# First stage of a transformer layer rebuilt as one pipeline over 128-token tiles

## The chip, the cores and the metric

The kernel runs on all 8 cores of one Trainium2 chip, in two dies of four cores. The cores do not talk to each other: each works out its own share of the tokens from its own copy of the inputs. The metric is the device time of the slowest core in microseconds (us). Engines are named as in the profile: PE is the matrix engine (PEld its weight loads), DVE the vector engine, ACT the scalar engine, POOL the engine that issues the converting DMAs, SP the engine that issues the plain ones.

## The reference, cut to what matters

One layer with pre-norm, attention and a mixture of eight gated feed-forward groups, batch 4, 2048 tokens, width 2048:

```python
def _layernorm(x, axis=-1, eps=1e-5):
    m = jnp.mean(x, axis=axis, keepdims=True)
    v = jnp.var(x, axis=axis, keepdims=True)
    return (x - m) / jnp.sqrt(v + eps)
# attention: 16 query heads, 4 key/value heads, head size 128
q = (x @ Wq).reshape(B, T, 16, 128).transpose(0, 2, 1, 3)
k = (x @ Wk).reshape(B, T, 4, 128).transpose(0, 2, 1, 3)
v = (x @ Wv).reshape(B, T, 4, 128).transpose(0, 2, 1, 3)
q = _apply_rope(q, cos, sin); k = _apply_rope(k, cos, sin)
# causal softmax with ALiBi, times v, times Wo
x = x + attn(_layernorm(x), ...)
x = x + ffn(_layernorm(x), ...)     # 8 groups of gate, up and down projections
```

Two cores share one batch element. Each needs the normalised input, keys and values of all its 2048 tokens (16 tiles of 128), and queries, attention, and feed-forward for its own 1024.

## The kernel before, in words

Each engine has one list of instructions, written by hand in program order (`p.emit`, `p.inc`), and waits on counting semaphores (`p.wait`). There is no planner: an instruction whose wait is not fulfilled holds everything behind it on the same engine. DMAs go out on two queues, SP's (plain) and POOL's (these read f32 and write bf16).

The first stage, from line 287 to 576, has four steps, one after the other.

- **Norm and transpose** (the loop over `tt`, 16 tiles). Each tile comes in as two halves of 1024 columns (`XL`, 4 slots). ACT sums a half (line 338), DVE squares and sums it (line 344), DVE makes mean and variance in five one-column instructions (lines 349 to 361), ACT takes logarithm and exponential for the reciprocal root (366, 369), DVE scales each half in f32 (382), PE transposes it as eight f32 blocks (392) and ACT copies the result out as bf16 into `XLN` (401), which holds the normalised input with the width on the partitions. The sixteen constant tables go out on SP's queue before the first tile, and DVE, ACT and PE wait for the last of them.
- **Keys** (the first loop over `c`, 4 heads). A slab of `Wk` comes through POOL into one of two `WKV` slots; 64 matmuls of 512 columns (line 436) fill two PSUM buffers; then in two halves ACT copies (454), PE rotates with `JROT` (459), and DVE multiplies by cosine, by sine, and adds (466, 469, 472) into `KT`. The next head's matmuls wait for that last addition.
- **Values** (the second loop over `c`). 64 matmuls (line 491), DVE copies out (503, 504), PE transposes back to token-major in f32 (511), DVE copies into `VTOK` (519).
- **Queries** (the loop over `h`, 16 heads). `Wq` slabs in two `WSL` slots, 32 matmuls (line 542), copy (557), rotation (562), products and sum (569, 572, 575). The first two slabs are asked for once the transposes are done, so they are in place long before the queries begin.

Then follow attention (`build_p2`, from line 645), output projection, second norm and routing (`build_p3`, from 798), and the feed-forward (`build_p4`, from 1072). The issue of all DMAs is line 182.

Of the kernel before, what the change touches and what calls it, by code (L numbers as in the profile page):

```python
# [16 lines left out]
F32 = mybir.dt.float32  # L17
BF16 = mybir.dt.bfloat16
# [46 lines left out]
def _f32(a):  # L65
    return np.ascontiguousarray(a, dtype=np.float32)


def stage_host(inputs):
# [10 lines left out]
    for jp in range(64):  # L80
# [3 lines left out]
        "Wq": _f32(inputs["L0_attn_Wq"]), "Wk": _f32(inputs["L0_attn_Wk"]),  # L84
        "Wv": _f32(inputs["L0_attn_Wv"]), "Wo": _f32(inputs["L0_attn_Wo"]),
# [104 lines left out]
def build(taps=(), upto=4, sub=99):  # L190
# [6 lines left out]
    din("Wq", (D, D), F32); din("Wk", (D, 512), F32); din("Wv", (D, 512), F32)  # L197
# [89 lines left out]
    for s_, d_ in [(IDNBF, dr["IDN_BF"]), (IDNF, dr["IDN_F32"]), (JROT, dr["JROT"]),  # L287
                   (ONESBF, dr["ONES_BF"]), (ONESF, dr["ONES_F32"]),
                   (ONESROW[0:1, :], dr["ones_row"]),
                   (ALIBIK, dr["alibi_k"]), (CLAMPK, dr["clampk"]),  # L290
                   (IOTA64[0:64, :], dr["iota64"]),
                   (SGRP[0:64, :], dr["Sgrp"]), (GMASK[0:64, :], dr["Gmask"]),
                   (SG8[0:64, :], dr["Sg8"]),
                   (COS2K, dr["COS2_K"]), (SIN2K, dr["SIN2_K"]),
                   (COS2Q, dr["COS2_Q"]), (SIN2Q, dr["SIN2_Q"])]:
        ld_const = p.dma("sy", s_, d_)
    wl_inv = p.dma("gp", INVF[0:1, 0:64], dr["inv_flat"])

# [6 lines left out]
    cEPS = 62

    def scr(col):
        return SCR[:, col:col + 1]

    ldc = p.cnt["LD"]  # L310
    p.wait("ve", "LD", ldc)
    p.wait("se", "LD", ldc)
    p.wait("te", "LD", ldc)
    p.emit("ve", lambda v: v.memset(SCR[:, 62:63], EPS))
    prev_ve_tok = [0, 0, 0, 0]
    prev_sq_tok = [0, 0, 0, 0]
    prev_rtok = [0, 0, 0, 0]
    prev_nv_tok = [0, 0]
    tpose_done = []
    evac_done = []  # L320
    last_norm_te = 0
    for tt in range(16):
        par = tt % 4
        def scr(col, par=None, _S=SCR):
            return _S[:, col:col + 1]
        def scrp(col, par):
            return SCR[:, 12 * par + col:12 * par + col + 1]
        for hc in (0, 1):
            slot = (tt * 2 + hc) % 4
            p.wait("sy", "VE", ve_xl_free[slot])  # L330
            p.wait("sy", "SE", se_xl_free[slot])
            xld.append((f"LX{slot}", p.dma("sy", XL[slot], x_r[tt, hc], sem=f"LX{slot}")))
        for hc in (0, 1):
            slot = (tt * 2 + hc) % 4
            p.wait("se", *xld[tt * 2 + hc])
            p.wait("se", "VE", prev_ve_tok[par])
            p.wait("se", "SE", prev_sq_tok[par])
            rtok = p.inc("se", lambda s_, sl=slot, par=par, c=(cS0, cS1)[hc]: s_.activation(
                HJUNK, XL[sl], AF.Copy, accum_out=scrp(c, par)), "SE")
            prev_sq_tok[par] = rtok  # L340
            p.wait("ve", *xld[tt * 2 + hc])
            p.wait("ve", "VE", prev_rtok[par])
            sq_tok = p.inc("ve", lambda v, sl=slot, par=par, c=(cQ0, cQ1)[hc]:
                v.scalar_tensor_tensor(
                    out=VJUNK, in0=XL[sl], scalar=1.0, in1=XL[sl],
                    op0=ALU.mult, op1=ALU.mult, accum_out=scrp(c, par)), "VE")
            prev_rtok[par] = sq_tok
        p.wait("ve", "SE", rtok)
        t1 = p.inc("ve", lambda v, par=par: v.tensor_tensor(
            out=scrp(cSUM, par), in0=scrp(cS0, par), in1=scrp(cS1, par), op=ALU.add), "VE")  # L350
        p.wait("ve", "VE", sq_tok)
        t2 = p.inc("ve", lambda v, par=par: v.tensor_tensor(
            out=scrp(cSQ, par), in0=scrp(cQ0, par), in1=scrp(cQ1, par), op=ALU.add), "VE")
        p.wait("ve", "VE", t1)
        t3 = p.inc("ve", lambda v, par=par: v.tensor_scalar(out=scrp(cM, par), in0=scrp(cSUM, par),
                   scalar1=1.0 / D, scalar2=None, op0=ALU.mult), "VE")
        p.wait("ve", "VE", t3)
        t4 = p.inc("ve", lambda v, par=par: v.tensor_scalar(out=scrp(cMSQ, par), in0=scrp(cM, par),
                   scalar1=scrp(cM, par), scalar2=None, op0=ALU.mult), "VE")
        p.wait("ve", "VE", t4)  # L360
        ve_tok = p.inc("ve", lambda v, par=par: v.scalar_tensor_tensor(
            out=scrp(cVAR, par), in0=scrp(cSQ, par), scalar=1.0 / D, in1=scrp(cMSQ, par),
            op0=ALU.mult, op1=ALU.subtract), "VE")
        prev_ve_tok[par] = ve_tok
        p.wait("se", "VE", ve_tok)
        s1 = p.inc("se", lambda s_, par=par: s_.activation(scrp(cTMP, par), scrp(cVAR, par), AF.Ln,
                   bias=scr(cEPS)), "SE")
        p.wait("se", "SE", s1)
        se_tok = p.inc("se", lambda s_, par=par: s_.activation(scrp(cR, par), scrp(cTMP, par), AF.Exp,
                       scale=-0.5), "SE")  # L370
        p.wait("ve", "SE", se_tok)
        ve_tok = p.inc("ve", lambda v, par=par: v.tensor_scalar(
            out=scrp(cNMR, par), in0=scrp(cM, par), scalar1=scrp(cR, par), scalar2=-1.0,
            op0=ALU.mult, op1=ALU.mult), "VE")
        p.wait("ve", "VE", ve_tok)
        p.wait("se", "VE", ve_tok)
        for hc in (0, 1):
            slot = (tt * 2 + hc) % 4
            se_xl_free[slot] = se_tok
            p.wait("ve", "TE", te_norm_free[par % 2])  # L380
            p.wait("ve", "VE", prev_nv_tok[par % 2])
            nv_tok = p.inc("ve", lambda v, sl=slot, par=par: v.tensor_scalar(  # L382
                out=XLNORMP[par % 2], in0=XL[sl], scalar1=scrp(cR, par), scalar2=scrp(cNMR, par),
                op0=ALU.mult, op1=ALU.add), "VE")
            prev_nv_tok[par % 2] = nv_tok
            ve_xl_free[slot] = nv_tok
            p.wait("te", "VE", nv_tok)
            ps = PS[2 + hc]
            if len(evac_done) >= 2:
                p.wait("te", "SE", evac_done[-2])  # L390
            for j in range(8):
                fn = (lambda t_, j=j, ps=ps, par=par: nc.tensor.transpose(  # L392
                    ps[:, j * 128:(j + 1) * 128],
                    XLNORMP[par % 2][:, j * 128:(j + 1) * 128], IDNF))
                if j == 7:
                    te_norm_free[par % 2] = p.inc("te", fn, "TE")
                else:
                    p.emit("te", fn)
            p.wait("ve", "TE", te_norm_free[par % 2])
            p.wait("se", "TE", te_norm_free[par % 2])  # L400
            ev = p.inc("se", lambda s_, ps=ps, hc=hc, tt=tt: s_.copy(
                out=XLN.rearrange("p (hh q) -> p hh q", q=2048)[:, hc * 8:hc * 8 + 8,
                    tt * 128:(tt + 1) * 128],
                in_=ps.rearrange("p (a b) -> p a b", b=128)), "SE")
            evac_done.append(ev)
# [932 lines left out]
```

How the kernel before makes its waits and increments, by code:

```python
    def inc(self, eng, fn, sem, n=1):  # L165
        self.cnt[sem] += n
        h = self.sem[sem]
        self.ops[eng].append(lambda e, fn=fn, h=h, n=n: fn(e).then_inc(h, n))
        return self.cnt[sem]
# [1 line left out]
    def wait(self, eng, sem, val):  # L171
        if val <= 0:
            return
        h = self.sem[sem]
        self.ops[eng].append(lambda e, h=h, v=val: e.wait_ge(h, v))
```

## Time and profile before

| what | value |
|---|---|
| median of 3 runs | 3483.87 us (3472.26 to 3488.24) |
| profiled execution, slowest core (core 2), span | 3483.0 us |
| what lies around the span, against the median | 0.9 us |
| spans of the 8 cores in it | 3459.6 to 3483.0 us |
| PE busy | 2939.4 us, 84% of the span |
| DVE busy | 1045.2 us, 30% |
| ACT busy | 432.8 us, 12% |

The page gives no other time of the profiled execution than its span; it lies 0.9 us under the median of the timed runs, and the two are used as one. In the views below times are microseconds unless marked ns. In a view of stretches each engine's figure is its busy time, (x) its instructions, PEclk the clock that PE was granted as a share of 2.4 GHz, then the mean share of the 16 DMA engines and the bytes that they moved. A group of instructions reads: line, engine, operation, output and inputs, count, then busy time and mean ns of one. A timeline row reads: start, duration, engine, line, and in brackets the idle time before it with what ended it. For a run of matmuls the duration goes from the first start to the last end.

### The profile page before, as it was taken

How to read it: one execution, taken by the hardware profiler on the slowest of the kernel's cores; microseconds unless marked ns; L12 is line 12 of the kernel's file. 1: busy time of each engine (PE TensorE's matmuls, PEld its weight loads, DVE VectorE, ACT ScalarE, POOL GpSimd, SP SyncE). 2: the span in 40 equal slices, each digit the busy share in tenths (PEclk: the TensorE clock that was granted, in tenths of full speed). 3: DMA queues.
4: the chain of work that ended last, by engine and by line, in shares of the span. 5: the costliest groups of instructions: out<-in, count | busy, mean ns of one | idle time of the engine just before them, and what ended most of it. 6: DMA issues, size and time to landing. Idle time of an engine off the chain costs nothing.

```text
span 3483.0 us, 33988 instructions; the slowest of 8 cores (3459.6 to 3483.0 us)
## 1 busy us (share of the span) xinstructions
PE 2939.4 (84%) x12367; PEld 1317.6 (38%) x12602; DVE 1045.2 (30%) x1358; ACT 432.8 (12%) x663; POOL 385.3 (11%) x350
## 2 busy tenths in 40 slices
PE   2356787788765997899999999999999999999986
PEld 1222332122233456343443443443443433434434
DVE  2433134433452125313214114123123123133123
ACT  2320011233453110000000000000000000000000
POOL 0000010000000100111111111111111111111110
PEclk9998897555786995899999999999999999999997
DMA  5312264000002620787676676776775876776744
GB/s 130 88 36 25 19 60 46 1 1 13 1 1 85 67 24 5 69 80 68 65 73 67 67 78 59 69 77 63 73 73 55 81 71 60 73 74 63 76 46 122
DMA packets 640647, 200.52 MB, mean 58 GB/s; under 512 B 632027, under 2 KB 632540, under 8 KB 639206
## 3 DMA queue, kind: packets, MB, share of 16 engines
q0 software_dynamic: 628208, 159.67, 47.6%
q1 hardware_dynamic: 12278, 38.67, 3.8%
q8 instruction: 105, 1.72, 0.2%
q14 instruction: 56, 0.46, 0.1%
HBM read 349.57 MB, written 8.39 MB: 103 GB/s over the span
## 4 chain that ended last, share of the span: by engine, by line
PE 73%; DMA 9%; DVE 8%; issue 5%; ACT 4%; DVEq 0%; SPq 0%; ACTq 0%; POOLq 0%
PE PS L1215 17%; PE PS L1209 17%; PE PS L1260 13%; DMA AR<-downT 6%; PE PS L542 3%; DVE AR L779 3%; PE PS L768 3%; PE PS L773 2%; PE PS L869 2%; PE PS L436 2%; PE PS L392 2%; PE PS L491 2%; PE PS L960 2%; PE PS L1169 1%; DMA AR<-x_perm 1%
## 5 line engine op out<-in xcount | busy, mean ns | idle before, releaser
L1209 PE MATMUL PS<-AR 128*128 128x512 bf16 x2759 | 826.2, 379 | 4.9 <-DVE AR L1176 1.9
L1215 PE MATMUL PS<-AR 128*128 128x512 bf16 x2760 | 826.4, 379 | 3.0
L1260 PE MATMUL PS<-AR 128*128 128x512 bf16 x2755 | 649.0, 390 | 39.6 <-DMA AR<-downT 25.5
L1260 PEld LDWEIGHTS PS<-AR 128*128 128x128 bf16 x2816 | 273.3, 100 | 416.2 <-issue 127.2
L1234 DVE TENSOR_TENSOR AR<-PS,AR 128x1024 bf16<-128x1024 f32 x88 | 107.7, 1224 | 1009.1 <-ACT AR L1229 1009.1
L1209 PEld LDWEIGHTS PS<-AR 128*128 128x128 bf16 x2816 | 275.7, 98 | 335.1 <-issue 3.5
L1215 PEld LDWEIGHTS PS<-AR 128*128 128x128 bf16 x2816 | 275.7, 98 | 333.1 <-issue 1.4
L1229 ACT ACTIVATE AR<-PS 128x1024 bf16<-128x1024 f32 x88 | 90.1, 1024 | 1811.7 <-PE PS L1215 1811.7
L1272 DVE TENSOR_TENSOR AR<-AR,PS 128x1024 f32<-128x1024 f32 x128 | 156.3, 1221 | 468.7 <-PE PS L1260 468.7
L768 PE MATMUL PS<-AR 128*128 128x512 bf16 (+3 forms) x355 | 153.2, 433 | 101.7 <-DVE AR L756 99.8
L747 ACT ACTIVATE AR<-PS,AR 128x384 bf16<-128x384 f32 (+3 forms) x365 | 198.5, 577 | 306.3 <-PE PS L717 127.5
L182 POOL DMA_DIRECT2D AR<-gateT x88 | 100.8, 1145 | 1032.9 <-PE PS L1215 1022.8
L182 POOL DMA_DIRECT2D AR<-downT x128 | 137.1, 1071 | 666.4 <-PE PS L1169 484.9
L392 PE MATMUL PS<-AR 128*128 128x128 f32 x256 | 62.1, 424 | 160.4 <-DVE AR L382 141.9
L773 PE MATMUL PS<-AR 128*128 128x512 bf16 (+3 forms) x363 | 162.1, 451 | 5.6 <-DVE PS L731 3.3
L1176 DVE TENSOR_TENSOR AR<-PS,AR 128x1024 bf16<-128x1024 f32 x128 | 154.3, 1217 | 3.5 <-PE PS L1169 3.3
L756 DVE TENSOR_TENSOR AR<-AR 128x128 bf16<-128x128 bf16 x365 | 75.7, 223 | 248.3 <-ACT AR L747 246.4
L869 PE MATMUL PS<-AR 128*128 128x512 bf16 x501 | 113.3, 383 | 5.2 <-DMA AR<-Wo 4.4
L542 PE MATMUL PS<-AR 128*128 128x512 bf16 x502 | 115.3, 386 | 2.2 <-DVE AR L519 1.7
L768 PEld LDWEIGHTS PS<-AR 128*128 128x128 bf16 x365 | 39.9, 109 | 201.9 <-issue 194.6
L779 DVE RECIPROCAL AR<-PS 128x512 f32<-128x512 f32 x32 | 107.4, 3357 | 26.8 <-PE PS L773 26.8
L392 PEld LDWEIGHTS PS<-AR 128*128 128x128 f32 x256 | 50.2, 223 | 171.9 <-issue 171.9
(124 smaller groups left out, 1848.2 us busy)
## 6 DMA issues: line engine op xcount, KB each, us to landing
AR<-gateT POOLq DMA_DIRECT2D x88, 512.0 KB, 6.3
AR<-upT POOLq DMA_DIRECT2D x88, 512.0 KB, 8.2
AR<-downT POOLq DMA_DIRECT2D x128, 352.0 KB, 5.3
AR<-x_perm SPq DMA_DIRECT2D x48, 512.0 KB, 4.5
AR<-Wq POOLq DMA_DIRECT2D x16, 512.0 KB, 8.5
AR<-Wo POOLq DMA_DIRECT2D x16, 512.0 KB, 6.5
out<-AR SPq DMA_DIRECT2D x8, 1024.0 KB, 3.9
AR<-Wk POOLq DMA_DIRECT2D x4, 512.0 KB, 9.0
```

The costliest lines, as they stand in the source:

```text
L182: return self.inc(q, lambda e, o=out, i=in_: e.dma_start(out=o, in_=i), sem, 16)
L392: fn = (lambda t_, j=j, ps=ps, par=par: nc.tensor.transpose(ps[:, j * 128:(j + 1) * 128], XLNORMP[par % 2][:, j * 128:(j + 1) * 128], IDNF))
L542: fn = (lambda t_, hh=hh, tc=tc, ps=ps, sl=slot: nc.tensor.matmul(ps[:, tc * 512: tc * 512 + 512], WSL[sl][:, hh * 128:(hh + 1) * 128], XL ...
L747: ncols=ncols, sl6=sl6: s_.activation(PSB[sl6][:, 0:ncols], scs[:, 0:ncols], AF.Exp, bias=ALIBIK[:, h * 16 + kp: h * 16 + kp + 1], scale=C ...
L768: ncolsj=ncolsj, first=first, last=last: nc.tensor.matmul(OS[:, 128 * sj:512], VTOK[:, (kpj * 4 + kv) * 128:(kpj * 4 + kv + 1) * 128], PSB ...
L773: ncolsj=ncolsj, first=first, last=last: nc.tensor.matmul(OS[:, 512 + 128 * sj:1024], ONESBF, PSB[sl4j][:, 0:ncolsj], start=first, stop=la ...
L779: r1 = p.inc("ve", lambda v, OS=OS: v.reciprocal(out=RECIPB, in_=OS[:, 512:1024]), "VE")
L869: fn = (lambda t_, dh=dh, tc=tc, ps=ps, sl=slot: nc.tensor.matmul(ps[:, tc * 512:tc * 512 + 512], WSL[sl][:, dh * 128:(dh + 1) * 128], OT[ ...
L1209: fn = (lambda t_, hh=hh, tc=tc, psG=psG, sl=sg: nc.tensor.matmul(psG[:, tc * 512:(tc + 1) * 512], GSL[sl][:, hh * 128:(hh + 1) * 128], XG ...
L1215: fn = (lambda t_, hh=hh, tc=tc, psU=psU, sl=su: nc.tensor.matmul(psU[:, tc * 512:(tc + 1) * 512], USL[sl][:, hh * 128:(hh + 1) * 128], XG ...
L1260: fn = (lambda t_, it=it, tc=tc, psD=psD, sl=sd: nc.tensor.matmul(psD[:, tc * 512:(tc + 1) * 512], DSL[sl][:, it * 128:(it + 1) * 128], AP ...
L1272: x2_add[hh] = p.inc("ve", lambda v, hh=hh, psD=psD: v.tensor_tensor(out=X1T[:, hh * 1024:(hh + 1) * 1024], in0=X1T[:, hh * 1024:(hh + 1) ...
```

## The change

The first three steps become one loop over 128-token tiles.

- `Wk` and `Wv` are laid out on the host so that one partition's rows lie next to each other, and are loaded whole into `WK` and `WV` by four DMAs each on POOL's queue, values first.
- The tiles of `x` come as whole tiles (`XR`, 4 slots). Four are asked for at the start; two of them, the bf16 unit matrix and `JROT` go ahead of the constant tables.
- `norm(t)`: four `bn_stats` over 512 columns and one `bn_aggr` on DVE give mean and variance; ACT takes logarithm and exponential; one DVE instruction over 2048 columns subtracts, multiplies and writes bf16 (`XNB`, 2 buffers).
- `tpose(t)`: sixteen bf16 transposes into a PSUM buffer read as bf16, one ACT copy of 2048 columns into `XLN`.
- `vproj(t)`: 16 matmuls with the tile of `XLN` as the weights and 512 columns of `WV` moving, so that the values come out token-major; one ACT copy.
- `kproj(c, kv)`: 16 matmuls for one key head over the 512 tokens of chunk `c`, one ACT copy. `krope(c, kv)`: one rotation on PE, two products and a sum on DVE, 512 columns each.
- The queries are left as they are, but the first two slabs of `Wq` now wait for the last DVE instruction of the new loop, since `WSL` overlaps `WV` and the new buffers `ROT`.
- In attention, waits on semaphores of the old input slots and weight slots are dropped, and one on PE's count is added.

The order of the whole loop, and the parts that set it:

```diff
+    def norm(t):
+        mv = MV[t % 2]
+        p.wait("ve", *xr_ld[t])
...
+        for k in range(4):
+            bn = p.inc("ve", lambda v, t=t, k=k: v.bn_stats(
+                out=BNS[:, k * 6:(k + 1) * 6], in_=XR[t % 4][:, k * 512:(k + 1) * 512]), "VE")
...
+        ag_tok[t] = p.inc("ve", lambda v, mv=mv: v.bn_aggr(out=mv[:, 0:2], in_=BNS), "VE")
+        p.wait("se", "VE", max(ag_tok[t], eps_tok))
...
+        p.wait("ve", "SE", r_)
...
+        xnb_tok[t] = p.inc("ve", lambda v, t=t, mv=mv: v.tensor_scalar(
+            out=XNB[t % 2], in0=XR[t % 4], scalar1=mv[:, 0:1], scalar2=mv[:, 3:4],
+            op0=ALU.subtract, op1=ALU.mult), "VE")
...
+        if t + 4 < 16:
+            p.wait("sy", "VE", xnb_tok[t])
+            load_x(t + 4)
...
+    for t in range(4):
+        norm(t)
+        tpose(t)
+        if t >= 1:
+            vproj(t - 1)
+    for c in range(4):
+        for kv in range(4):
+            t = 4 * (c + 1) + kv
+            if t < 16:
+                norm(t)
+                tpose(t)
+            kproj(c, kv)
+            if t <= 16:
+                vproj(t - 1)
+            elif kv > 0:
+                krope(c, kv - 1)
+            if t < 16:
+                krope(c, kv)
+    krope(3, 3)
...
         for h in range(NH if sub >= 3 else 0):
             slot = h % 2
             p.wait("gp", "TE", te_wq_free[slot])
+            if h < 2:
+                p.wait("gp", "VE", p1a_ve)
```

`krope` begins with PE waiting for ACT's copy of the same head's keys, issues the rotation, and then puts the two products and the sum on DVE, the second product waiting for the rotation. `vproj(t)` waits for `tpose(t)`'s copy and for `vproj(t - 1)`'s copy; for `t == 0` also for the four parts of `WV`.

## Rows read from the trace of the kernel before

**Rows 1.** The page's chain that ended last, shares of the span by engine.
```profile
PE 73%; DMA 9%; DVE 8%; issue 5%; ACT 4%; DVEq 0%; SPq 0%; ACTq 0%; POOLq 0%
```
**Rows 2.** Stretches of core 2: norm, keys, values, queries, attention; length first.
```profile
0.00:222.60 222.60, 62.10 (x256) 50.49 (x258) 81.59 (x193) 75.89 (x129) 3.17 (x7) 1.00 0.41 97
222.60:322.40 99.80, 68.40 (x266) 27.66 (x270) 28.68 (x24) 9.08 (x9) 4.57 (x4) 0.84 0.23 21
322.40:421.80 99.40, 74.99 (x314) 36.84 (x321) 19.22 (x16) 0.00 (x0) 4.57 (x4) 0.83 0.24 22
421.80:567.00 145.20, 121.83 (x532) 52.68 (x544) 53.90 (x46) 16.19 (x16) 15.99 (x14) 0.98 0.57 51
567.00:1000.00 433.00, 341.32 (x1055) 103.11 (x1074) 185.49 (x424) 160.86 (x293) 2.28 (x2) 0.61 0.04 7
```
**Rows 3.** Timeline of one tile of the norm step, from variance to transpose.
```profile
142.62 0.16 DVE L361 SCALAR_TENSOR_TENSOR AR<-AR 128x1 f32<-128x1 f32 x1
142.87 0.29 ACT L366 ACTIVATE AR<-AR 128x1 f32<-128x1 f32 x1 [1.20 <-DVE AR L361]
143.26 0.20 ACT L369 ACTIVATE AR<-AR 128x1 f32<-128x1 f32 x1
143.57 0.21 DVE L372 TENSOR_SCALAR AR<-AR 128x1 f32<-128x1 f32 x1 [0.79 <-ACT AR L369]
144.03 0.81 DVE L382 TENSOR_SCALAR AR<-AR 128x1024 f32<-128x1024 f32 x1 [0.24 <-DVE AR L372]
145.09 1.94 PE L392 MATMUL PS<-AR 128*128 128x128 f32 x8 [6.81 <-DVE AR L382]
```
**Rows 4.** Groups by form: products, reciprocal, copies, rotations, the first table load.
```profile
L783 DVE TENSOR_TENSOR AR<-PS,AR 128x512 bf16<-128x512 f32 x32 | 22.1, 692 | 3.3
L779 DVE RECIPROCAL AR<-PS 128x512 f32<-128x512 f32 x32 | 107.4, 3357 | 26.8 <-PE PS L773 26.8
L557 ACT CAST AR<-PS 128x1024 bf16<-128x1024 f32 x16 | 16.2, 1012 | 233.3 <-PE PS L542 233.3
L459 PE MATMUL PS<-AR 128*128 128x512 bf16 x15 | 4.9, 408 | 13.5 <-ACT AR L454 13.5
L338 ACT ACT_TABLE_LOAD x1 | 1.3, 1283 | 29.7 <-DMA AR<-x_perm 29.7
```
**Rows 5.** Timeline of PE: transposes of the values, first two heads of the queries.
```profile
415.63 1.07 PE L511 MATMUL PS<-AR 128*128 128x128 f32 x8 [2.67 <-DVE AR L504]
418.18 1.94 PE L511 MATMUL PS<-AR 128*128 128x128 f32 x8 [1.48 <-DVE AR L519]
421.81 9.95 PE L542 MATMUL PS<-AR 128*128 128x512 bf16 x31 [1.69 <-DVE AR L519]
433.61 7.07 PE L542 MATMUL PS<-AR 128*128 128x512 bf16 x32
```
**Rows 6.** Stretches: two of eight slabs of 64 matmuls, the eight together.
```profile
271.67:288.65 16.98, 16.78 (x63) 6.87 (x64) 0.00 (x0) 0.00 (x0) 0.00 (x0) 0.83 0.00 1
398.05:413.05 15.00, 14.86 (x62) 6.36 (x62) 0.00 (x0) 0.00 (x0) 0.00 (x0) 0.92 0.01 1
sum 126.81, PE 125.53 PEld 52.59 DVE 0.00 ACT 0.88 POOL 0.00; mean PE 15.69 PEld 6.57 DVE 0.00 ACT 0.11 POOL 0.00
```
**Rows 7.** A stretch of eight microseconds in the middle of the queries.
```profile
450.00:458.00 8.00, 6.95 (x32) 3.26 (x34) 3.58 (x3) 0.85 (x1) 1.14 (x1) 1.00 0.72 65
```
**Rows 8.** The page's DMA queues (packets, MB written, share of 16 engines) and HBM traffic.
```profile
q0 software_dynamic: 628208, 159.67, 47.6%
q1 hardware_dynamic: 12278, 38.67, 3.8%
HBM read 349.57 MB, written 8.39 MB: 103 GB/s over the span
```
**Rows 9.** DMA issues up to 700 us: KB written each, median us to landing.
```profile
AR<-Wq POOLq DMA_DIRECT2D x16, 512.0 KB, 8.5
AR<-Wo POOLq DMA_DIRECT2D x2, 512.0 KB, 14.0
```

More of the change, by code:

```diff
@@ L285, in build, with load_x @@
     taps_avail = {}
-    for s_, d_ in [(IDNBF, dr["IDN_BF"]), (IDNF, dr["IDN_F32"]), (JROT, dr["JROT"]),
+    for s in ([f"XR{k}" for k in range(4)] + [f"WKC{k}" for k in range(4)] + [f"WVC{k}" for k in range(4)]
+              + ["LDE0", "LDE1"]):
+        p.sem[s] = nc.alloc_semaphore(s); p.cnt[s] = 0
+    XR = [f32v(65536 + k * 8192, 2048) for k in range(4)]
+    XNB = [bfv(122880 + k * 4096, 2048) for k in range(2)]
+    WK = bfv(163840, 16 * 512)
+    WV = bfv(180224, 16 * 512)
+    ROT = [f32v(196608, 512), f32v(198656, 512)]
+    RAWK = [bfv(208128 + k * 1024, 512) for k in range(2)]
+    BNS = f32v(210176, 24)
+    MV = [f32v(210304 + k * 64, 16) for k in range(2)]
+    x_r = dr["x_perm"].rearrange("(tt p) d -> tt p d", p=128)
+    xr_ld = {}
+    def load_x(t):
+        xr_ld[t] = (f"XR{t % 4}", p.dma("sy", XR[t % 4], x_r[t], sem=f"XR{t % 4}"))
+    for t in range(2):
+        load_x(t)
+    idn_ld = p.dma("sy", IDNBF, dr["IDN_BF"], sem="LDE0")
+    jrot_ld = p.dma("sy", JROT, dr["JROT"], sem="LDE1")
+    for t in range(2, 4):
+        load_x(t)
+    for s_, d_ in [(COS2K, dr["COS2_K"]), (SIN2K, dr["SIN2_K"]),
+                   (IDNF, dr["IDN_F32"]),
                    (ONESBF, dr["ONES_BF"]), (ONESF, dr["ONES_F32"]),
@@ L305, in build @@
[L305 to L405, printed above, removed]
@@ new lines, in tpose @@
+    def tpose(t):
+        ps = PS[2 + t % 2].bitcast(BF16)
+        p.wait("te", "VE", xnb_tok[t])
+        if t == 0:
+            p.wait("te", "LDE0", idn_ld)
+            p.wait("te", "LDE1", jrot_ld)
+        if t >= 2:
+            p.wait("te", "SE", xln_tok[t - 2])
+        for j in range(16):
+            fn = (lambda t_, j=j, t=t, ps=ps: nc.tensor.transpose(
+                ps[:, j * 128:(j + 1) * 128], XNB[t % 2][:, j * 128:(j + 1) * 128], IDNBF))
+            if j == 15:
+                tp_tok[t] = p.inc("te", fn, "TE")
+            else:
+                p.emit("te", fn)
+        p.wait("se", "TE", tp_tok[t])
+        xln_tok[t] = p.inc("se", lambda s_, t=t, ps=ps: s_.copy(
+            out=XLN.rearrange("p (hh q) -> p hh q", q=2048)[:, :, t * 128:(t + 1) * 128],
+            in_=ps.rearrange("p (a b) -> p a b", b=128)), "SE")
@@ new lines, in build, with vproj @@
+    PSV = PS[1][:, 0:512]
+    PSJ = PS[1][:, 512:1024]
+    v_tok = {}
+    def vproj(t):
+        p.wait("te", "SE", xln_tok[t])
+        if t > 0:
+            p.wait("te", "SE", v_tok[t - 1])
+        tok = 0
+        for hh in range(16):
+            if t == 0 and hh % 4 == 0:
+                p.wait("te", *wv_ld[hh // 4])
+            fn = (lambda t_, t=t, hh=hh: nc.tensor.matmul(
+                PSV, XLN[:, hh * 2048 + t * 128: hh * 2048 + t * 128 + 128],
+                WV[:, hh * 512:(hh + 1) * 512], start=(hh == 0), stop=(hh == 15)))
+            if hh == 15:
+                tok = p.inc("te", fn, "TE")
+            else:
+                p.emit("te", fn)
+        p.wait("se", "TE", tok)
+        v_tok[t] = p.inc("se", lambda s_, t=t: s_.copy(
+            out=VTOK[:, t * 512:(t + 1) * 512], in_=PSV), "SE")
@@ new lines, in build, with kproj @@
+    raw_tok = {}
+    rot_tok = {}
+    mul_tok = {}
+    rope_tok = {}
+    def kproj(c, kv):
+        n = c * 4 + kv
+        ps = PS[0][:, (n % 2) * 512:(n % 2) * 512 + 512]
+        p.wait("te", "SE", xln_tok[4 * c + 3])
+        if n >= 2:
+            p.wait("te", "SE", raw_tok[n - 2])
+        tok = 0
+        for hh in range(16):
+            if n == 0 and hh % 4 == 0:
+                p.wait("te", *wk_ld[hh // 4])
+            fn = (lambda t_, ps=ps, hh=hh, kv=kv, c=c: nc.tensor.matmul(
+                ps, WK[:, hh * 512 + kv * 128: hh * 512 + kv * 128 + 128],
+                XLN[:, hh * 2048 + c * 512: hh * 2048 + c * 512 + 512],
+                start=(hh == 0), stop=(hh == 15)))
+            if hh == 15:
+                tok = p.inc("te", fn, "TE")
+            else:
+                p.emit("te", fn)
+        p.wait("se", "TE", tok)
+        if n >= 2:
+            p.wait("se", "TE", rot_tok[n - 2])
+            p.wait("se", "VE", mul_tok[n - 2])
+        raw_tok[n] = p.inc("se", lambda s_, n=n, ps=ps: s_.copy(out=RAWK[n % 2], in_=ps), "SE")
@@ new lines, in krope @@
+    def krope(c, kv):
+        n = c * 4 + kv
+        sl = slice(c * 512, c * 512 + 512)
+        p.wait("te", "SE", raw_tok[n])
+        if n >= 1:
+            p.wait("te", "VE", rope_tok[n - 1])
+        rot_tok[n] = p.inc("te", lambda t_, n=n: nc.tensor.matmul(
+            PSJ, JROT, RAWK[n % 2], start=True, stop=True), "TE")
+        if n == 0:
+            p.wait("ve", "LD", ld_all)
+        p.wait("ve", "SE", raw_tok[n])
+        if n >= 1:
+            p.wait("ve", "VE", rope_tok[n - 1])
+        mul_tok[n] = p.inc("ve", lambda v, n=n, sl=sl: v.tensor_tensor(
+            out=ROT[0], in0=RAWK[n % 2], in1=COS2K[:, sl], op=ALU.mult), "VE")
+        p.wait("ve", "TE", rot_tok[n])
+        sm = p.inc("ve", lambda v, sl=sl: v.tensor_tensor(
+            out=ROT[1], in0=PSJ, in1=SIN2K[:, sl], op=ALU.mult), "VE")
+        p.wait("ve", "VE", sm)
+        rope_tok[n] = p.inc("ve", lambda v, kv=kv, sl=sl: v.tensor_tensor(
+            out=KT[:, kv * 2048 + sl.start: kv * 2048 + sl.stop],
+            in0=ROT[0], in1=ROT[1], op=ALU.add), "VE")
```

171 lines of the change are left out of this document (40 added, 131 removed).

## The prediction

> **What bounds the kernel now.** I read the page's chain first: PE holds 73% of it [rows 1], but that is an average over stages of different kinds, and the change touches only the first. So next the stretches by stage [rows 2]. Norm and transpose take 222.6 us in which PE, DVE and ACT are busy 62, 82 and 76: no engine is full, they hand one tile to and fro. Keys take 99.8 with 68 of PE, values 99.4 with 75. So 421.8 us pass before the queries, and everything from there on is code that the change leaves as it is. The timeline of one tile then shows the hand-to-hand chain: variance, two ACT steps, scaling, transposes, each starting when the other ends [rows 3].
>
> PE's work in this stage is far smaller than its time. A matmul of 512 columns comes every 0.216 us at full clock (32 in 7.07, the last taking 0.38: 6.69 / 31) [rows 5], so 128 for each of four heads, keys and values, 512 in all, are 111 us. The question is how much of the gap the new order closes.
>
> **The new loop, step by step.** DVE works strictly in its order. `krope(n)` ends with a product that waits for the rotation on PE, the last thing in PE's list for that turn; the statistics of the next tile stand behind it. And PE's next turn begins with the transposes, which wait for that tile's scaling. So within a turn DVE's part and PE's part do not overlap: the turn is their sum.
>
> - Product and sum of the rotation, 512 columns: 0.69 each [rows 4] and 0.1 for each handover (as between the steps of [rows 3]): 1.58.
> - Four statistics over 512 columns: no such operation in this trace. The nearest row, one pass over 512 columns, has 0.69 [rows 4]: 2.76. From below, at twice that rate like the scaling (0.81 for 1024 against one column at 0.21, so 0.3 for 512 and its fixed 0.2 [rows 3]): 2.0. From above, at the reciprocal's 3.36 [rows 4]: 13.4. I take 2.76, a plain read of each element. The aggregation over 24 numbers: 0.3, a one-column instruction and a handover [rows 3].
> - From the end of the variance to the first instruction behind the exponential: 143.57 - 142.78 = 0.79 [rows 3].
> - Scaling 2048 columns: 0.21 + 2048 x (0.81 - 0.21) / 1024 = 1.41 [rows 3]; above, at the product's pace, 2.2 [rows 4]; below, if bf16 output halves it, 0.8.
> - To PE: 145.09 - 144.84 = 0.25 [rows 3]. Sum on DVE and ACT: 7.1.
> - Sixteen bf16 transposes. Eight in f32 take 1.94, or 1.07 when they come soon after dense matmuls [rows 5]: two clock levels. PEclk reads 1.00 over the norm step [rows 2], yet its transposes took 1.94 [rows 3], the slow time; there I trust the durations. A bf16 block has half the bytes: half of 0.243, 1.95 for sixteen at the low level. Bounds: 1.07 (half of the fast time) and 3.9 (no cheaper than f32).
> - 32 matmuls for keys and values, dense. At 0.216 they are 6.9. But after a pause PE restarts at 1.2 GHz: eight slabs of 64 took 126.8, 15.85 each, from 15.0 to 17.0, at a granted clock of 0.92 and 0.83 in the shortest and the longest [rows 6], where 64 x 0.216 is 13.8. So a burst after a pause costs 2.0 more (1.2 to 3.2). The slabs' pauses are 9 to 10 us with a little PE work in them; mine is 7.1 with none. I take 8.9.
> - Rotation 0.4, one matmul of [rows 4] as it finishes.
>
> Turn: 7.1 + 1.95 + 8.9 + 0.4 = 18.3 us. There are twelve (tiles 4 to 15). ACT has about 4 us in a turn (2 for the wide copy, 0.6 for each of two small ones from [rows 4], 0.5 for the root) and hides beside the matmuls; without that cover the wide copy alone would add 2 per turn.
>
> **The start.** The converting queue writes 159.67 MB and reads twice that (319 + 30 of the other queue's loads = 349.6) [rows 8]. The plain queue moves 38.67 MB in 3.8% of 16 engines' 3483 us: 293 GB/s. One part of `WV` reads 1.05 MB: at that pace 3.6 us. Bounds: 1.8 if only the written bytes count; 5.4 at today's short pieces (47.6% of the span over 159.67 MB, for 0.52 MB). The eight parts are 28.7, the first five tiles and the tables (8.9 MB) 30.4. Both queues share the engines, so with 3.5 us of issue `WV` is complete at about 32 and tile 4, which stands behind the tables on SP's queue, lands at 62.5 (47 to 77).
>
> Until 32 the first `vproj` waits. Its copy stands on ACT ahead of tile 2's logarithm, so tiles 2 and 3 go through one by one: copy 0.7, root 0.8, scaling 1.4, handover 0.25, transposes 1.95, 16 matmuls 6 to 7 at the low level: about 11.5 each, to 57.9. That hides behind tile 4's landing. Tile 4's turn then ends its PE part at 62.5 + 16.8 (a turn without rotation products) = 79.3.
>
> **The end.** Eleven more turns: 201, to 280.6. Five groups of 16 matmuls (keys of the last chunk, values of the last tile) run dense, 17.3; with rotations, the last copy and the last products 20.7: 301.3. Now the moved load: the first `Wq` slab was in place long before, and now is asked for only here: 1.15 of issue in front of 8.4 of flight, rounded from the median 8.5 [rows 9], 9.6 in all (14.0 as for a pair issued together [rows 9]). Queries start at 310.9 instead of 421.8, cold in both cases (31 matmuls in 9.95 [rows 5]). While POOL waits for this, only further `Wq` slabs stand behind it. SP's list holds only the tiles of `x`, each asked for four turns ahead (1.05 MB in 73 us), and what attention loads. The waits dropped from attention were long fulfilled: nothing. Attention runs 433 us at 0.61 [rows 2] either way.
>
> Sum: 421.8 - 310.9 = 110.9 us less, from the profiled span of 3483.0 to 3372.1; the runs' median lies 0.9 higher, so 3373.
>
> **Rivals.**
>
> 1. *The clock never rises in a turn.* Then 32 matmuls take twice 6.9, 13.7, not 8.9: 12 x 4.8 = 57 more, 3430. For it: 7 us of idleness in every turn, and attention, full of small waits, holds only 0.61 [rows 2]. Against: every slab rose within its 15 us [rows 6]. The Trainium skill, "TensorE: Matmul & The Clock Gate", section "HAM oscillation - how this bites in real kernels", describes bursts cut by waits that start each time at 1.2 GHz; with bursts as short as its example every turn would run at the low level, and the time would be this rival's. The trace agrees on the restart, with 0.83 and 0.92 over the slabs shown, but no burst of it stayed low to its end.
> 2. *The clock stays high.* The queries hold 1.00 with PE idle for 1.05 of 8.00 us [rows 7]. Then 12 x (2.0 + 0.9 for transposes) = 35 less: 3338. Against: the transposes in [rows 5] lost the high level after far less idleness than 7 us.
> 3. *Statistics are slow* (the other side). If `bn_stats` iterates per element as the reciprocal does, 3.36 instead of 0.69: 10.7 per turn, 128 over twelve turns, and the first four tiles' 60 us of DVE push tile 4 back by 11: 3512, slower than before. It decides from 110.9 / 48 + 0.69 = 3.0 us per instruction. For it: no row shows the operation. Against: the other passes over elements take 0.4 to 0.7 per 512 [rows 3, 4].
> 4. *Two table loads per tile.* ACT's first function is now the logarithm, not the copy. If the two no longer share a table, two loads of 1.28 [rows 4] lie on each turn: 31 more, 3404. Against: in the trace one load in front of the first sum serves copies, logarithm and exponential alike. The Trainium skill, "ScalarE: Activation LUTs", section "Table sets: the hidden batching unit", names one set that holds both, and gives 2.66 us for every switch; by that figure, my estimate is 64 more, 3437.
> 5. *Full overlap.* If DVE could prepare the next tile beside PE, a turn would be PE's 8.3 us, 120 less: 3253. It would need another order than the one written.
>
> **How the numbers follow.** Forecast 0.59, rival 1 0.12, 2 0.17, 3 0.05, 4 0.05, 5 0.02. The forecast's own range is 3340 to 3405 (tile 4 early or late by 15, pauses costing 1.2 to 3.2 per turn, transposes 11 less or 24 more, `Wq` 4 more). For eight times in ten: down to 3320, below rival 2 with an early start, and up to 3430, where rival 1 ends. A measurement of this kernel tells about 0.5%, 17 us, from no change; only rival 3 comes near or beyond: slower 0.04, same 0.02, faster 0.94.
>
> **What would show it.** In the trace after: a turn of about 18 us between transposes of neighbouring tiles; PE idle about 7 us in each, released by DVE's scaling; statistics near 0.69; transposes near 0.12; granted clock in the loop well below 1.00; tile 4's statistics released by its DMA at about 62; queries begun near 311, released by `Wq`. The prediction is wrong if DVE's part of a turn overlaps PE's, if a turn is above 23 or below 15, or if the stages behind the queries change length.

## The result, and the profile after

The changed kernel takes 3365.97 us, median of its runs (3355.22 to 3376.01), against 3486.05 for the kernel before on the same chip: a ratio of 0.9668, 95% interval [0.9635, 0.9701]. The prediction said 3373, with 3320 to 3430 around it. The profiled execution of the changed kernel took 3362.71 us, and its slowest core, core 2, spanned 3361.2; before it spanned 3483.0. So 121.8 us are to be found in the trace. Ratios here and below leave out executions in which the cores of a die ran at a lower granted clock for much of the span; medians do not, so a median can stand above what its ratio says.

The page's span and its chain of waits read almost as before [rows 1]: PE holds one point more of it, which fits a first stage, in which PE waited, that has become shorter.

```profile
span 3361.2 us, 33404 instructions; the slowest of 8 cores (3340.4 to 3361.2 us)
PE 74%; DMA 10%; DVE 8%; issue 4%; ACT 2%; SPq 1%; DVEq 0%; ACTq 0%; POOLq 0%
```

The stretches of core 2 by stage answer to [rows 2]: start up to tile 4, the loop over tiles 4 to 15, the end of the stage with the load of `Wq`, queries, attention, the rest.

```profile
0.00:60.90 60.90, 19.44 (x111) 10.44 (x112) 16.32 (x26) 12.19 (x16) 5.13 (x13) 0.94 0.98 233
60.90:266.00 205.10, 121.15 (x586) 62.46 (x599) 72.90 (x108) 42.39 (x60) 0.00 (x0) 0.79 0.15 51
266.00:300.00 34.00, 18.26 (x79) 7.91 (x80) 8.22 (x12) 2.93 (x5) 2.35 (x2) 0.78 0.34 31
300.00:445.00 145.00, 119.82 (x530) 51.78 (x538) 56.29 (x48) 16.19 (x16) 17.41 (x16) 0.99 0.54 51
445.00:880.00 435.00, 342.73 (x1073) 106.11 (x1096) 188.28 (x430) 164.47 (x301) 0.85 (x1) 0.62 0.04 7
880.00:3361.20 2481.20, 2263.58 (x9926) 1043.27 (x10115) 671.60 (x648) 167.01 (x210) 353.02 (x319) 0.94 0.64 66
```

The first three lines stand where norm, keys and values stood before. The queries begin at 298.08 instead of 421.81, 123.7 us earlier; from there to the end it is 3063.1 us now and was 3061.2 (3483.0 - 421.8). Everything gained was gained in the first stage, and 1.9 us went elsewhere, less than the eight cores of this execution differ by in that part (3046 to 3064 us). In the loop PE is busy 121 of 205 us at a granted clock of 0.79, between its two levels of 1.2 and 2.4 GHz.

The timeline of one turn shows where the other 84 go. It runs from one rotation on PE (line 453) to the next:

```profile
144.34 0.38 PE L453 MATMUL PS<-AR 128*128 128x512 bf16 x1
144.83 0.69 DVE L463 TENSOR_TENSOR AR<-PS,AR 128x512 f32<-128x512 f32 x1 [2.13 <-PE PS L453]
145.62 0.69 DVE L466 TENSOR_TENSOR AR<-AR 128x512 bf16<-128x512 f32 x1
146.23 2.46 DVE L351 BATCH_NORM_STATS2 AR<-AR 128x6 f32<-128x512 f32 x4
148.87 0.27 DVE L355 BATCH_NORM_AGGREGATE AR<-AR 128x2 f32<-128x24 f32 x1 [0.17 <-DVE AR L351]
149.23 0.29 ACT L357 ACTIVATE AR<-AR 128x1 f32<-128x1 f32 x1 [4.05 <-DVE AR L355]
149.61 0.20 ACT L359 ACTIVATE AR<-AR 128x1 f32<-128x1 f32 x1
150.06 1.35 DVE L364 TENSOR_SCALAR AR<-AR 128x2048 bf16<-128x2048 f32 x1 [0.93 <-ACT AR L359]
151.66 1.86 PE L382 MATMUL PS<-AR 128*128 128x128 bf16 x16 [6.94 <-DVE AR L364]
153.32 4.78 PE L433 MATMUL PS<-AR 128*128 128x512 bf16 x15
157.93 3.62 PE L406 MATMUL PS<-AR 128*128 128x512 bf16 x16
161.39 0.38 PE L453 MATMUL PS<-AR 128*128 128x512 bf16 x1
```

Read it from the top: the rotation ends, DVE does the product and the sum that belong to it, and only then the statistics of the next tile. PE's next instruction, a transpose, waits 6.94 us for DVE's scaling. Then PE works, and DVE has only the product by the cosine to do before the next rotation (line 460, 0.69 us; it is left out above, as are ACT's copies). Twelve rotations start between 76.05 and 263.77: 17.06 us per turn. Over the loop the group of the transposes carries nearly all of PE's idle time, released by the scaling; of its 91.9 us 14.9 stand in front of tile 4, most of that before the loop's stretch begins:

```profile
L382 PE MATMUL PS<-AR 128*128 128x128 bf16 x192 | 22.4, 310 | 91.9 <-DVE AR L364 91.9
L351 DVE BATCH_NORM_STATS2 AR<-AR 128x6 f32<-128x512 f32 x48 | 29.6, 679 | 15.9 <-DMA AR<-x_perm 15.9
```

The start and the end of the stage, from timelines of PE, DVE and POOL: the first transposes wait for the small matrix `JROT`, tile 4 for its DMA, the queries for `Wq`.

```profile
21.81 1.86 PE L382 MATMUL PS<-AR 128*128 128x128 bf16 x16 [21.81 <-DMA AR<-JROT]
60.88 1.29 DVE L351 BATCH_NORM_STATS2 AR<-AR 128x6 f32<-128x512 f32 x2 [15.89 <-DMA AR<-x_perm]
284.18 0.38 PE L453 MATMUL PS<-AR 128*128 128x512 bf16 x1 [2.11 <-DVE AR L466]
286.79 2.35 POOL L188 DMA_DIRECT2D AR<-Wq  x2 [280.28 <-DVE AR L466]
298.08 4.42 PE L518 MATMUL PS<-AR 128*128 128x512 bf16 x10 [13.52 <-DMA AR<-Wq]
```

### The profile page after: what moved, and what is told of

It is laid out like the page before. It is cut to its first block, busy times and chain, and to the rows that moved or that the text cites. A ratio compares the mean times of both kernels' runs of the same rounds, so it can differ in the third digit from the quotient of the medians.

```text
span 3361.2 us, 33404 instructions; the slowest of 8 cores (3340.4 to 3361.2 us)
## 1 busy us (share of the span) xinstructions
PE 2885.0 (86%) x12301; PEld 1282.0 (38%) x12538; DVE 1013.6 (30%) x1270; ACT 405.2 (12%) x607; POOL 378.8 (11%) x350
## 4 chain that ended last, share of the span: by engine, by line
PE 74%; DMA 10%; DVE 8%; issue 4%; ACT 2%; SPq 1%; DVEq 0%; ACTq 0%; POOLq 0%
PE PS L1181 18%; PE PS L1187 18%; PE PS L1232 14%; DMA AR<-downT 7%; PE PS L518 3%; PE PS L740 3%; DVE AR L751 3%; PE PS L745 2%; PE PS L841 2%; PE PS L433 2%; PE PS L932 2%; PE PS L1141 1%; PE PS L692 1%; DMA AR<-x_perm 1%; SPq L188 1%
## 5 line engine op out<-in xcount | busy, mean ns | idle before, releaser
L740 PE MATMUL PS<-AR 128*128 128x512 bf16 (+3 forms) x358 | 155.6, 435 | 93.2 <-DVE AR L728 91.6
L745 PE MATMUL PS<-AR 128*128 128x384 bf16 (+3 forms) x363 | 161.4, 449 | 9.5 <-DVE AR L728 4.3
L382 PE MATMUL PS<-AR 128*128 128x128 bf16 x256 | 28.2, 298 | 123.8 <-DVE AR L364 102.0
L1211 DVE TENSOR_TENSOR AR<-AR 128x1024 bf16<-128x1024 bf16 x88 | 107.8, 1225 | 16.3 <-DVE AR L1206 16.3
```

The costliest lines, as they stand in the source:

```text
L740: ncolsj=ncolsj, first=first, last=last: nc.tensor.matmul(OS[:, 128 * sj:512], VTOK[:, (kpj * 4 + kv) * 128:(kpj * 4 + kv + 1) * 128], PSB ...
L745: ncolsj=ncolsj, first=first, last=last: nc.tensor.matmul(OS[:, 512 + 128 * sj:1024], ONESBF, PSB[sl4j][:, 0:ncolsj], start=first, stop=la ...
```

## The experiments

The kernel before ran again beside each of the three sets of experiments: 3494.42, 3481.68 and 3479.16 us (medians). Each ratio below is to the kernel before as it ran beside that experiment.

### The norm asked for one tile ahead

The theory: the turn is a sum only because of the order in DVE's list. The rival: it is work of PE or ACT that sets it.

```diff
+    norm(4)
     for c in range(4):
         for kv in range(4):
             t = 4 * (c + 1) + kv
             if t < 16:
-                norm(t)
                 tpose(t)
+            if t + 1 < 16:
+                norm(t + 1)
             kproj(c, kv)
```

> Only the program order is changed: each turn issues the next tile's statistics, root and scaling before this turn's keys, values and rotation. In the changed kernel a turn takes 17.06 us, 6.94 of them PE idle until the scaling, and the first query matmul starts at 298.1. Theory (the turn is the sum of DVE's and PE's parts, because the next statistics stand behind the rotation's products on DVE): DVE's part now runs beside the matmuls, the turn falls to PE's own work, 16 transposes 1.0, 32 matmuls 6.9 and the rotation 0.4, about 8.4 us; twelve turns give some 100 us, the queries start near 200, the whole comes to about 3270. Rival (something else than DVE's order holds the turn, ACT's copies or the handovers themselves): the turn stays near 17 and the queries near 298, the whole near 3366.

Measured: 3259.3 us, ratio 0.9333 [0.9278, 0.9388]. In the timeline of one turn the statistics of the next tile now run beside the 32 matmuls, and nothing on PE carries an idle time:

```profile
82.43 0.38 PE L453 MATMUL PS<-AR 128*128 128x512 bf16 x1
82.65 1.06 PE L382 MATMUL PS<-AR 128*128 128x128 bf16 x16
83.54 3.62 PE L433 MATMUL PS<-AR 128*128 128x512 bf16 x16
84.32 2.47 DVE L351 BATCH_NORM_STATS2 AR<-AR 128x6 f32<-128x512 f32 x4
86.99 3.62 PE L406 MATMUL PS<-AR 128*128 128x512 bf16 x16
90.45 0.38 PE L453 MATMUL PS<-AR 128*128 128x512 bf16 x1
```

A turn takes 8.02 us. The stretch from 80 to 180 us and the start of the queries:

```profile
80.00:180.00 100.00, 100.00 (x584) 50.24 (x582) 64.04 (x95) 38.28 (x54) 0.00 (x0) 1.00 0.19 64
196.27 4.00 PE L520 MATMUL PS<-AR 128*128 128x512 bf16 x9 [12.90 <-DMA AR<-Wq]
```

PE is busy all 100 us, at the full clock. The queries begin 102 us earlier than in the changed kernel. Not one instruction was taken out: nine microseconds of each turn hung on the place of `norm` in a list that DVE works through in order. The rival fails: neither PE's work nor ACT's copies held the turn near 17.

### The old order of steps with the new instructions

If the turn is a sum, the interleaving itself brings nothing. So the loop was taken apart again: all norms and transposes, then all values, then all keys with their rotations.

```diff
-    for t in range(4):
+    for t in range(16):
         norm(t)
         tpose(t)
...
+    for t in range(16):
+        vproj(t)
+    for n in range(16):
+        kproj(n // 4, n % 4)
+        if n > 0:
+            krope((n - 1) // 4, (n - 1) % 4)
```

> The instructions of the changed kernel in the old order of steps: norm and transpose of all 16 tiles, then all values, then all keys with their rotation. Rival to the pipeline as the cause of the gain: cheaper instructions are. Theory A (the gain comes from cheaper and fewer instructions and from loads asked for early, while the pipelined turn, in which DVE and PE take turns, overlaps next to nothing): norm takes DVE's part alone, 5.2 us a tile, from tile 4's landing at 61 to about 125; values 16 times 4.4 (the single PSUM bank waits for each copy), keys 16 times 3.5: the queries start near 270, 28 us earlier than in the pipelined order, the whole about 3338. Theory B (the overlap of the steps is what gains): the old order gives most of the 124 us back, the queries start beyond 350, the whole above 3415.

Measured: 3376.64 us, ratio 0.9571 [0.9506, 0.9635]; the profiled execution took 3341.3 us and spans 3339.8, 21.4 less than the changed kernel. Rows of its timelines, one tile of the norm and the first matmuls of the queries:

```profile
103.45 1.87 ACT L389 COPY AR<-PS 128x2048 bf16<-128x2048 bf16 x1 [3.80 <-PE PS L382]
105.22 0.30 ACT L357 ACTIVATE AR<-AR 128x1 f32<-128x1 f32 x1
106.05 1.34 DVE L364 TENSOR_SCALAR AR<-AR 128x2048 bf16<-128x2048 f32 x1 [1.99 <-ACT AR L359]
107.65 1.86 PE L382 MATMUL PS<-AR 128*128 128x128 bf16 x16 [4.29 <-DVE AR L364]
278.25 8.82 PE L509 MATMUL PS<-AR 128*128 128x512 bf16 x32 [12.63 <-DMA AR<-Wq]
```

A tile of the norm takes 6.16 us, not the 5.2 expected: the next tile's logarithm stands on ACT behind the 1.87 us copy of this tile. So the queries begin at 278.25 and not near 270, but still 19.8 us before those of the interleaved kernel. The gain over the kernel before does not need the interleaving: it stays without it, and the order of the changed kernel costs about 20 us of it. What is left as its cause are the cheaper steps (one pass of statistics, bf16 transposes, values without a way back through PE, weights that are there in time); how much each of them brings, no run tells.

### Work on PE in the pause

To price the clock, 28 matmuls whose result nobody reads were put into the pause of each turn from tile 5 on.

```diff
+                if t > 4:
+                    filler(t)
                 tpose(t)
```

> In turns 5 to 15 PE runs 28 extra matmuls of 512 columns, whose results nobody reads, into the PSUM buffer of the coming transposes, in the pause before them; they replace nothing. Theory (after the pause of 6.9 us PE comes back at 1.2 GHz, and a turn pays for it): with the pause filled the sixteen transposes take 1.05 instead of 1.86, the 32 matmuls 6.9 instead of 8.0, the turn shrinks by about 1.7 us, eleven turns by 19, the queries start near 280, the whole about 3348, and the granted clock in the loop reads 1.00. Rival (the slow transposes and the slow first matmuls come from something else than the idle pause, such as the handover or the weight loads): the durations stay, and the fillers cost nothing or their own overhang: queries near 298 or later.

Measured: 3330.96 us, ratio 0.955 [0.9487, 0.9612]. More work, and less time. The stretch of 100 us in the loop, and one turn on PE:

```profile
80.00:180.00 100.00, 93.04 (x511) 44.62 (x509) 38.44 (x56) 23.65 (x32) 0.00 (x0) 1.00 0.22 74
157.85 1.05 PE L382 MATMUL PS<-AR 128*128 128x128 bf16 x16 [1.26 <-DVE AR L364]
158.74 3.62 PE L433 MATMUL PS<-AR 128*128 128x512 bf16 x16
162.19 3.62 PE L406 MATMUL PS<-AR 128*128 128x512 bf16 x16
165.64 0.38 PE L453 MATMUL PS<-AR 128*128 128x512 bf16 x1
```

The granted clock reads 1.00, the level of 2.4 GHz. Against the turn shown above, the transposes take 0.89 from their start to the keys' (1.66 before) and the 32 matmuls 6.90 (8.07 before): 0.77 and 1.17, together 1.94 per turn, and the turn went from 17.06 to 15.18. So the lower clock after each pause is worth 1.9 us per turn, about 21 of the 24 us by which the queries came earlier (273.82); the rest lies in the start of the loop (1.8) and the load of `Wq` (1.7). DVE's part between a rotation and the next transposes stayed as it was.

### The statistics done twice

```diff
+        for k in range(4):
+            p.inc("ve", lambda v, t=t, k=k: v.bn_stats(
+                out=BNS2[:, k * 6:(k + 1) * 6], in_=XR[t % 4][:, k * 512:(k + 1) * 512]), "VE")
```

> Each tile's four statistics are done a second time into a buffer that nobody reads, ahead of the real ones. Theory (DVE's part lies bare in every turn): the turn grows by the whole 2.46 us of four statistics, twelve turns by 29.5, the queries start near 328, the whole near 3396. Rival (DVE has slack in a turn; PE or ACT sets it): less than 5 us in all, queries near 300.

Measured: 3462.42 us, ratio 0.9757 [0.9693, 0.9821]; the profiled execution took 3402.11. Rows of its slowest core, core 2 (the real statistics, the transposes behind them, the values' matmuls of the last turn, the queries' start), then two of core 6 in the same execution:

```profile
142.12 2.46 DVE L355 BATCH_NORM_STATS2 AR<-AR 128x6 f32<-128x512 f32 x4
147.53 1.86 PE L386 MATMUL PS<-AR 128*128 128x128 bf16 x16 [9.31 <-DVE AR L368]
296.54 4.38 PE L410 MATMUL PS<-AR 128*128 128x512 bf16 x16
339.40 3.15 PE L522 MATMUL PS<-AR 128*128 128x512 bf16 x7 [14.26 <-DMA AR<-Wq]
```

```profile
291.58 3.62 PE L410 MATMUL PS<-AR 128*128 128x512 bf16 x16
324.83 9.40 PE L522 MATMUL PS<-AR 128*128 128x512 bf16 x32 [9.39 <-DMA AR<-Wq]
```

The pause grew from 6.94 to 9.31, nearly by the whole 2.46 of added work: DVE's part lies bare, and the rival, less than 5 us in all, is out. On core 2 the queries began 41 us later, not 30, and on cores 0 to 5 36 to 46. But that is not the price of the pause alone: these six, from some point between 193 and 213 us on, took 4.38 us for sixteen matmuls that had taken 3.62 (the granted clock reads 0.81 behind the loop, where PE works without a break). Cores 6 and 7 kept to 3.62. On these two the eleven turns from the first rotation to the twelfth grew by 32.0 and 32.6 us, 2.9 to 3.0 per turn: 2.3 of it pause, the rest in the matmuls behind it. That their queries began 28.7 and 30.4 us later, as forecast, is partly luck, since their load of `Wq` took nearly 3 us less. The place was right and the size somewhat low: a longer pause costs more than its length.

### The load at the end, and the tables at the start

Three kernels on top of the norm asked for ahead, which ran again beside two of them. Early `Wq`: the first two slabs get buffers of their own and are asked for when tile 14 is scaled.

```diff
+    WQ2 = [bfv(81920 + k * 4096, 2048) for k in range(2)]
...
             if h < 2:
-                p.wait("gp", "VE", p1a_ve)
+                p.wait("gp", "VE", xnb_tok[14])
```

Late tables: the two small matrices ahead of all tiles, cosine and sine behind the request for tile 4, the other tables behind that for tile 7.

```diff
+        if t == 0:
+            tables(True)
...
+    tables(False)
```

The norm ahead once more:

> The same kernel as the one with the norm asked for one tile ahead, for comparison with two variants of it on the same chip. Both theories: a turn of 8.0 us again, queries begun near 196.3 us, about 12.9 us of it spent on the first pair of `Wq` slabs; time about 3262 us.

Early `Wq`:

> Norm one tile ahead as before, and the first two slabs of `Wq` go into buffers of their own (the input slot that is free after tile 14) as soon as tile 14 is scaled, instead of waiting for the loop's last addition. Theory (the load moved behind the loop is bare path: 11 to 14 us from the last addition to the first matmul): the slabs land within the loop's last 40 us, the queries begin right after the last addition, near 184.5 instead of 196.3, and everything behind is shifted by it: about 12 us less than the norm-ahead kernel, near 3250. The third and fourth slab still wait for the loop's end, but have two heads of queries (some 16 us) to land in, against 11 to 13. Rival (the load is only a sign that the queue on POOL is late): the first matmul still waits for a slab, now the third, and less than 4 us are gained, near 3260. Second rival: the 2 MB of reads slow the last tiles of the input; the turn grows above 8.3 us and part of the gain goes.

Early `Wq` and late tables:

> The kernel with early `Wq`, and the order of SP's queue changed: the small unit matrix and `JROT` go ahead of all tiles, cosine and sine come after tile 4 is asked for, and the other tables after tile 7. Theory (both queues share the 16 DMA engines, and what is asked for in the first 60 us is 12 MB whatever its order): tile 4 lands near 40 instead of 60.9 and the first transposes begin near 14 instead of 21.8, but the key weights then land only at 55 to 59, the first keys wait for them, and the queries begin only 3 to 5 us earlier than in the kernel with early `Wq`, near 180; time near 3246. Rival (the tables themselves held the start): the 3.4 MB in front of tile 4 cost their full time at 293 GB/s, 12 us; queries near 172, time near 3238. Second rival (the start is bound by DVE and PE, not by DMAs): nothing is gained, queries near 184.

Early `Wq` once more, and the tables alone:

> The kernel with early `Wq` again, because its queries began 11 us earlier on six cores while its time did not move: on the other two cores the granted clock had stayed at 0.81 through the loop. Theory (that clock belongs to the one execution, not to the kernel): all cores begin the queries near 184.8 us and the time comes to 3243, 10 below the norm-ahead kernel. Rival (asking for `Wq` within the loop itself holds the clock down on some cores, or the gain is lost behind the queries): the time stays near 3253.

> The norm-ahead order with only SP's queue changed (small matrices ahead of the tiles, tables behind tile 4 and tile 7), `Wq` asked for behind the loop as in the changed kernel. Theory (the tables in front of tile 4 cost 12 us at the start, the `Wq` load 11 us at the end, and the two add): queries begin near 196 - 12 = 184, released by `Wq`; time near 3241. Rival (the two overlap, one gain contains the other): queries near 176 or near 192, time below 3234 or above 3248.

| kernel | queries begin (8 cores) | median us | ratio to before, 95% interval |
|---|---|---|---|
| norm ahead, again | 192.2 to 197.1 | 3253.80 | 0.9356 [0.9325, 0.9387] |
| early `Wq` | 183.5 to 185.8, two cores 205.7 and 207.1 | 3253.63 | 0.9346 [0.9317, 0.9376] |
| early `Wq`, again | 183.2 to 185.5 | 3278.20 | 0.9341 [0.9305, 0.9378] |
| tables alone | 179.1 to 185.1 | 3258.53 | 0.9342 [0.9309, 0.9376] |
| early `Wq` and late tables | 172.5 to 173.9 | 3229.07 | 0.9282 [0.9258, 0.9306] |

The queries' first matmuls in the timelines of PE, first with early `Wq` (core 2), then with the tables alone (core 0), then with both (core 2, with the first keys' wait below):

```profile
185.65 8.67 PE L525 MATMUL PS<-AR 128*128 128x512 bf16 x32 [1.82 <-DVE AR L467]
```

```profile
183.96 6.26 PE L531 MATMUL PS<-AR 128*128 128x512 bf16 x19 [12.59 <-DMA AR<-Wq]
```

```profile
173.36 6.81 PE L536 MATMUL PS<-AR 128*128 128x512 bf16 x23 [1.82 <-DVE AR L475]
57.00 1.02 PE L439 MATMUL PS<-AR 128*128 128x512 bf16 x4 [0.74 <-DMA AR<-Wk]
```

With early `Wq` the queries are released by DVE's last addition, 1.82 us after PE's last work, and no longer by the DMA: some 11 us, as expected. The late tables brought some 12, the rival's figure, not the 3 to 5 of the theory. That theory had the landing of `Wk` right (the first keys wait until 57.00) and forgot that PE was itself not there before: it waits 0.74 us. Nor did the first transposes move to 14; they began at 20.43, released by the first tile's scaling: that tile landed later in this order, in which the two small matrices go ahead of it (its statistics began at 13.74 instead of 6.70).

In the queries' start the two savings add: 196 less 11 less 12 is 173. In the time only both together can be told from the kernel with the norm ahead (intervals that do not meet; 3253.80 less 3229.07 is 24.7); either alone cannot, and the 3243 and 3241 expected were missed by 10 or more. For early `Wq` the trace shows one reason: in the first profile cores 0 and 1, in the second cores 6 and 7 were granted 0.81 for a long stretch (80 to 180 us, and 200 to 340). The stretch 60 to 160 us of core 0 and core 2 in the first, one die, one execution:

```profile
60.00:160.00 100.00, 95.28 (x479) 46.00 (x480) 61.05 (x92) 35.16 (x51) 0.00 (x0) 0.79 0.29 104
60.00:160.00 100.00, 94.33 (x561) 49.16 (x574) 69.34 (x105) 41.08 (x59) 2.35 (x2) 0.95 0.41 112
```

PE is as busy on both, and one issues 479 matmuls, the other 561. In the second execution all eight cores began the queries on time, and cores 6 and 7 lost some 23 us behind that (attention begun at 357 and 359 us instead of 332 to 336). The pair that lags is not the same, and neither is the stage, and the profile of the kernel with its statistics done twice shows the same clock on six cores; this speaks for the execution and against the kernel, but no run shows what sets it off. With the tables alone no core shows it; but from attention's first matmul to the end the cores of that profile and of the norm-ahead one take between 2891.7 and 2924.9 us on the same instructions. The time is that of the slowest of eight such cores, and a spread of 33 us behind the stage can cover a gain of 11.

## Why the prediction was right

Point by point, by its steps:

- **The turn is a sum.** Right: PE idles 6.94 us in each turn, released by the scaling, and moving `norm` one tile ahead takes all of it away (8.02 per turn). Forecast 18.3, measured 17.06; over eleven turns 13.6 us less than forecast, the largest miss.
- **DVE's and ACT's 7.1** were 6.94 as PE's pause. Its parts: statistics 2.46 for four (0.68 each; 2.76 was forecast, within 2.0 to 13.4), root 0.93 (0.79), scaling 1.35 (1.41).
- **Matmuls 8.9** is the mis-sized term: 8.07 from the first key to the rotation. The restart cost 1.17, not 2.0, and lies under the bound of 1.2. The slabs of [rows 6], from which it came, began cold; here the sixteen transposes run ahead of the matmuls, at the low level (1.66 against 0.89 in the filled pause), and take part of the cold time on themselves. That part of the explanation is argued from the rows; no run took the transposes away.
- **Transposes 1.95**: 1.66 from their start to the keys', inside 1.07 to 3.9 and near half the f32 time.
- **The start, 79.3** at the end of the first turn: 76.4. Tile 4's statistics began at 60.88 (62.5 forecast). That tiles 2 and 3 hide behind it held, but not by the wait forecast for them: the first values began at 29.45, behind tile 1's transposes and with no wait for `WV` (32 was forecast), while `JROT`, which was not foreseen, held the first transposes until 21.81. Both misses cost nothing only because PE was done with tile 3's share at 51.4, well before tile 4 landed.
- **The end, 20.7**: 22.1, from 264.15 to the last addition at 286.22. The last rotation waits 2.11 us for DVE's sum of the one before it, as `krope` is written.
- **`Wq`, 9.6**: 11.9 from there to the first matmul (298.08), inside the 14.0 given as a pair's bound. The slabs came as a pair, and the value taken was that of a single one.

The sum of the misses is -2.9 - 13.6 + 1.4 + 2.3 = -12.8, and 310.9 - 12.8 is the 298.1 measured. The misses hardly cancel, so the closeness of the time is not luck; the largest of them, in the matmuls after the restart, is one of size and not of mechanism. Behind the queries 1.9 us were added, so the span is 10.9 under the forecast 3372.1.

Of the rivals, the clock that never rises (1) and the one that stays high (2) both failed in the rows of the turn: transposes at the slow time, `vproj` at 3.62 for sixteen, the fast time, in every turn of the loop. The Trainium skill's description of bursts cut by waits ("TensorE: Matmul & The Clock Gate", "HAM oscillation - how this bites in real kernels") holds here for the restart, turn after turn (1.86 us for the transposes, against 1.05 with the pause filled); its example, where a burst ends before the clock rises, does not: here the burst is some 10 us long, and its last sixteen matmuls take 3.62, the fast time. Slow statistics (3): 0.68 us each, and doubling them priced the bareness that this rival rested on. Two table loads per tile (4): one load in all sixteen tiles, so copy, logarithm and exponential share a table, as the Trainium skill, "ScalarE: Activation LUTs", has it ("Table sets: the hidden batching unit"). The 2.66 us for a switch, which the prediction takes from that page, no run here shows, since none switches. This is the load's only row:

```profile
L357 ACT ACT_TABLE_LOAD  x1: 1283/1283/1283, 11.0 to 11.0; - x1
```

Full overlap (5) was priced at 3253 and said to need another order: that order gave 3259.3 and 3253.80.

## What to carry to other kernels

Interleaving steps on several engines overlaps them only if, in each engine's own list, the first step of the next item stands ahead of the last step of this one; write down for each engine what stands in front of the next item's first instruction, and put it one item ahead. A pause on PE costs more than its length, here 1.9 us per turn on top of 6.9, so a stage that removes such a pause gains twice. And a load that is moved behind a loop, or tables in front of the tile that everyone waits for, can lie on the path with their whole flight: 11 and 12 us of the queries' start here, which buffers of their own and another order of the queue took away. And before a difference is put down to an edit, compare the cores of its trace: with the statistics done twice, six cores at a lower granted clock showed 36 to 46 us where the two others showed 29 and 30.

## What the runs showed of the hardware

- A DMA of 32 KB can take as long as one of many times its size: `JROT` landed 19.2 us after its issue behind two tiles of 1 MB, and 3.1 us in the kernel where it goes ahead of them. The converting loads were in flight beside it, and no run tells their share from the queue's. These are the DMA issues of the two kernels, the changed one first:

```profile
AR<-JROT SPq DMA_DIRECT2D x1, 32.0 KB, 19.2
```

```profile
AR<-JROT SPq DMA_DIRECT2D x1, 32.0 KB, 3.1
```

- Sixteen bf16 transposes in a stream take 1.05 us at the high level and 1.86 at the low one. In the norm of the kernel with the old order the granted clock reads 1.00 from 60 to 134 us while they take 1.86, as it did for the f32 ones [rows 2, 3]; there the durations, and not the granted clock, tell the level.
- A granted clock of 0.81, held for 100 us by two cores of a die (0.79 over 60 to 160 us, with its beginning) whose other two read 0.95 in the same stretch, with 16 matmuls in 4.37 us instead of 3.62; in another profile for 140 us by two cores, in a third by six. Each time it took both of cores 0 and 1, 2 and 3, 4 and 5, or 6 and 7. The Trainium skill, "TensorE: Matmul & The Clock Gate", "Seeing it yourself", names a limit of 13/16 (0.8125) that takes a whole die when three of its cores run dense matmuls. The share agrees; that it took two cores and left the other two is not what the page says.
